# Gate and up products of layer 1 over ten steps in place of eight, hidden quantisation from step ten

### Which function is being tuned?

```python
def fp4_quant_dequant(x):            # blocks of 16 along the last dim
    scale = jnp.maximum(jnp.max(jnp.abs(xb), -1, keepdims=True) / 6.0, 1e-12)
    idx = jnp.searchsorted(_MID, jnp.abs(xb / scale))
    return _GRID[idx] * jnp.sign(xb) * scale
def fp4_linear(x, w):
    return jnp.einsum('bsk,nk->bsn', fp4_quant_dequant(x), fp4_quant_dequant(w))

# _L1_attn_ref: q, k, v per head, then
scores = jnp.where(causal, jnp.einsum('bhtc,bhkc->bhtk', q, k) * scale, -jnp.inf)
out = jnp.einsum('bhtk,bhkc->bhtc', jax.nn.softmax(scores, axis=-1), v)   # then o_proj
# _L1_ffn_ref: H, I = 128, 352
h = silu(fp4_linear(x, w_gate)) * fp4_linear(x, w_up)
y = fp4_linear(h, w_down)

xn = _layernorm(x)
x = x + _L1_attn_ref(xn, ...) + _L1_ffn_ref(xn, ...)
```

### What was edited?

The tiles of the gate and up products are dealt out by `t * 10 // 16`, which gives two, two, one, two, one, two, two, one, two and one tile to steps 0 to 9. The quantisation starts at step 10, so each hidden transpose comes in step t + 13 and each down product in step t + 14. POOL rounds a unit in the same distance behind DVE as before. The second bank pair of the row maxima stays pB up to step 9 and becomes pC from step 10 on. Three waits are new: the transposes of the first maxima wait for the tiles of step 8, the tile of step 9 waits for the copy of these maxima, and the first transposed scores wait for the maxima of step 9.

```diff
--- before.py
+++ after.py
@@ -48,7 +48,8 @@
 STEPS = PAIRS1 + LAG + 5
 BLOCKS = PAIRS1 // 2
 VALUE_PARTS = (((0, 0, 256),), ((0, 256, 512),), ((1, 128, 512),), ((2, 256, 512),), ((3, 384, 512),))
-QUANT_AT = UNITS
+GATED = [[t for t in range(TILES) if t * LAG // TILES == k] for k in range(LAG)] + [[]] * 64
+QUANT_AT = LAG
 TILE_AT = QUANT_AT + 3
 PT_AT = (0, 640, 1024, 512)
 Q_PARTS = (0, 0, 1, 1, 0, 2)
@@ -232,7 +233,7 @@
         def max_pair(k, p):
-            return (pA, pC if k >= UNITS else pB)[(3 * k + p) % 2]
+            return (pA, pC if k >= LAG else pB)[(3 * k + p) % 2]
         PHASES = ((0, 512), (512, 1024), (1024, 1280))
@@ -436,8 +437,9 @@
             maxima_in_parts(0)
             for e in range(PAIRS1):
-                if e % 2 == 0 and e // 2 < UNITS:
-                    quantised_hidden(e // 2)
+                u = (e + LAG - QUANT_AT) // 2 - 1
+                if e % 2 == 0 and 0 <= u < UNITS:
+                    quantised_hidden(u)
                 if e % 8 == 6 and e // 8 + 1 < BATCH:
                     maxima_in_parts(e // 8 + 1)
                 slot = pT1[:, e % PT_SLOTS, :, :].rearrange("p a (k c) -> p (a k) c", c=P)
@@ -666,14 +668,13 @@
             for k in range(STEPS):
                 e = k - LAG
                 probs = 0 <= e < PAIRS1
-                for i in range(2) if k < UNITS else ():
-                    t = 2 * k + i
+                drain_maxima(k)
+                for t in GATED[k]:
                     act.wait_ge(s("gu_ps"), t + 1)
                     if t >= 2:
                         act.wait_ge(s("up_mul"), t - 1)
-                    act.activation(sg[:, i, :], (pC, pE)[i][:, 0, 0:I1], ACT.Silu).then_inc(s("silu_done"), 1)
-                drain_maxima(k)
+                    act.activation(sg[:, t % 2, :], (pC, pE)[t % 2][:, 0, 0:I1], ACT.Silu).then_inc(s("silu_done"), 1)
                 drain_values(e)
                 for p in exponentials_causal(e) if probs else ():
                     if p == 1:
@@ -1021,9 +1022,9 @@
                                               ALU.add).then_inc(s("down_added"), 1)
                         if i != 1:
                             quantise(k, p)
-                        if i >= 2 and k < UNITS:
-                            hidden_values(2 * k + i - 2)
-                if k == UNITS:
+                        for t in GATED[k][i - 2:i - 1] if i >= 2 else ():
+                            hidden_values(t)
+                if k == LAG:
                     dve.wait_ge(s("up_mul"), TILES)
                     dve.memset(pE[:, 0, :], 0.0).then_inc(s("pv_zero"), 1)
@@ -1464,6 +1465,8 @@
                     b = k // 8 - 1
                     pe.wait_ge(s("nm_l"), b + 1)
+                    if b == 0:
+                        pe.wait_ge(s("up_mul"), GATED[k][-1] + 1)
                     if e >= 6:
                         pe.wait_ge(s("on_done"), (e - 4) // 2)
                     for i in range(TPB):
@@ -1486,18 +1489,19 @@
 
                 for u in range(5):
-                    if u in (1, 3) and k < UNITS:
-                        t = 2 * k + u // 2
+                    for t in GATED[k][u // 2:u // 2 + 1] if u % 2 else ():
                         if t >= 2:
                             pe.wait_ge(s("up_mul"), t - 1)
+                        if k > 8:
+                            pe.wait_ge(s("nmT_done"), 1)
                         bank = (pC, pE)[t % 2]
                         lhs = xqT[:, t // TPB, (t % TPB) * P:(t % TPB + 1) * P]
                         pe.matmul(bank[:, 0, 0:I1], lhs, wguT[:, 0:I1], start=True, stop=True)
                         pe.matmul(bank[:, 1, 0:I1], lhs, wguT[:, I1:2 * I1], start=True, stop=True).then_inc(s("gu_ps"), 1)
                     if maxima and u % 2 == 0:
                         p = u // 2
-                        if k == UNITS and p == 0:
+                        if k == LAG and p == 0:
                             pe.wait_ge(s("up_mul"), TILES)
                         if 3 * k + p >= 2:
                             pe.wait_ge(s("m_done"), 4 * k + (-1, 0, 1)[p])
@@ -1514,7 +1518,9 @@
                             elif e == TAIL:
                                 pe.wait_ge(s("e_done"), 6 * e)
                                 pe.wait_ge(s("m_done"), 4 * PAIRS1)
-                            elif 6 * e + 2 * p + a >= 2:
+                            if e == 0:
+                                pe.wait_ge(s("m_done"), 4 * LAG)
+                            if e < TAIL and 6 * e + 2 * p + a >= 2:
                                 pe.wait_ge(s("e_done"), 6 * e + 2 * p + a - 1)
                             key_scores(e, p, a)
                     if u == 2:
```

### Where does the old version spend its time?

One profiled execution on the slowest core, in us unless ns is written; L12 is line 12 of the kernel. 1 busy time (PEld: TensorE's weight loads), 2 busy tenths in 40 slices (PEclk: granted clock), 3 DMA queues, 4 the chain that ended last, 5 costly groups with the idle time before them and its releaser, 6 DMA issues.

```text
span 756.0 us, 12294 instructions
## 1 busy us (share of the span) xinstructions
PE 648.7 (86%) x4633; PEld 371.6 (49%) x4633; DVE 558.3 (74%) x880; ACT 441.6 (58%) x719; POOL 329.5 (44%) x272
## 2 busy tenths in 40 slices
PE   3549999997799958999997889865988999999785
PEld 2126666766444536667766545433432444444232
DVE  5898999997355469999997247785899889857211
ACT  3838899997212258999997213343224556556673
POOL 5444666663003066666663132522004666542341
PEclk9968999999999989999999989996995899999898
DMA  6500000000000000000000000143200000000000
GB/s 183 145 0 2 1 1 1 2 1 1 1 1 0 0 2 1 1 2 2 1 2 1 2 0 1 42 127 93 75 0 4 1 3 2 1 4 2 32 15 15
DMA packets 17190, 14.51 MB, mean 19 GB/s; under 512 B 6210, under 2 KB 15212, under 8 KB 17132
## 3 DMA queue, kind: packets, MB, share of 16 engines
q1 hardware_dynamic: 17132, 13.73, 6.4%
HBM read 6.19 MB, written 1.05 MB: 10 GB/s over the span
## 4 chain that ended last, share of the span: by engine, by line
PE 42%; DVE 6%; issue 5%; ACT 3%; POOL 3%; SPq 1%; DMA 1%; ACTq 0%; POOLq 0%; DVEq 0%
PE pE L1427 5%; PE pB L1407 3%; PE pC L1281 3%; PE pB L1237 2%; PE pE L1320 2%; PE pA L1383 2%; PE pC L1202 1%; PE pA L1213 1%; PE pE L1206 1%; PE pA L1387 1%; SPq L323 1%; PE pB L1291 1%; PE pE L1262 1%; PE pA L1305 1%; PE pA L1306 1%
## 5 line engine op out<-in xcount | busy, mean ns | idle before, releaser
L372 POOL TENSOR_TENSOR arena<-arena 128x512 f32<-128x512 f32 x64 | 85.3, 1354 | 116.8 <-ACT arena L585 63.1
L381 POOL TENSOR_TENSOR rn<-ss,mhalf 128x16 f32<-128x16 f32 x32 | 104.8, 3275 | 14.5 <-DVE ss L869 11.5
L662 ACT ACTIVATE arena<-pB 128x512 f32<-128x512 f32 x132 | 64.2, 525 | 36.5 <-PE pB L1407 36.3
L446 POOL TENSOR_SCALAR_AFFINE_SELECT arena<-arena 128x256 f32<-128x256 f32 (+1 forms) x96 | 45.8, 502 | 81.4 <-ACT arena L662 57.5
L1281 PEld LDWEIGHTS pC<-arena 128*128 128x128 f32 x512 | 60.5, 193 | 17.2 <-ACT arena L545 17.1
L1281 PE MATMUL pC<-arena 128*128 128x128 f32 x512 | 65.9, 282 | 2.7 <-ACT arena L545 2.6
L1237 PE MATMUL pB<-identf,arena 128*128 128x128 f32 x256 | 37.6, 293 | 25.3 <-DVE arena L905 24.5
L1427 PE MATMUL pE<-arena 128*9 128x256 f32 (+2 forms) x640 | 50.5, 394 | 8.5 <-POOL arena L446 4.6
L1014 DVE TENSOR_REDUCE nm<-pA 128x2 f32<-128x1024 f32 (+1 forms) x64 | 51.0, 817 | 7.2 <-PE pA L1387 6.9
L541 ACT ACTIVATE arena<-pB 64x512 f32<-64x512 f32 x64 | 37.9, 592 | 31.0 <-PE pB L1237 30.5
L522 ACT ACTIVATE arena<-pC,b1e_sb 128x512 f32<-128x512 f32 (+1 forms) x24 | 16.4, 683 | 60.0 <-PE pC L1202 60.0
(11 more groups left out here) (238 smaller groups left out, 1517.4 us busy)
## 6 DMA issues: line engine op xcount, KB each, us to landing
arena<-arena SPq DMA_DIRECT2D x48, 128.0 KB, 2.4
arena<-wqkv SPq DMA_DIRECT2D x2, 768.0 KB, 5.2
x_tok<-x SPq DMA_DIRECT2D x4, 256.0 KB, 3.9
out<-lru_out SPq DMA_DIRECT2D x4, 256.0 KB, 2.3
arena<-w SPq DMA_DIRECT2D x2, 341.0 KB
rope_sb<-rope SPq DMA_DIRECT2D x1, 512.0 KB, 5.1
arena<-wo SPq DMA_DIRECT2D x2, 256.0 KB
arena<-nmT SPq DMA_DIRECT2D x24, 8.0 KB
```

The source lines that it names most:

```text
L372: pool.tensor_tensor(ropeA[:, v].rearrange("p (h d) -> p h d", h=HEADS), raw[:, g % 2, v].rearrange("p (h d) -> p h d", h=HEADS), table[:, ...
L381: pool.tensor_tensor(rn[:, g % 2, :], ss[:, g % 2, :], mhalf[:, :], ALU.pow).then_inc(s("rn_done"), 1)
L446: pool.affine_select(v, v, [[0, v.shape[1]], [1, P]], ALU.is_ge, zero, base=0, channel_multiplier=-1).then_inc(s("e_masked"), 1)
L662: act.activation(slot[:, a, lo:hi], pB[:, a, 0:hi - lo], ACT.Exp).then_inc(s("e_done"), 1)
```

### How long did it take before?

| what | us |
|---|---|
| time, median of 3 (lowest to highest) | 752.4 (751.57 to 760.14) |
| the profiled execution: own time, span in the profile | 757.74, 756.0 |
| PE busy | 648.7 (86%) |
| DVE busy | 558.3 (74%) |
| ACT busy | 441.6 (58%) |
| POOL busy | 329.5 (44%) |

### What happened to the run time?

Change in run time: +0.39%.

The changed kernel takes 760.84 us (median of 22 runs) against 758.58 us (22 runs) before, a ratio of 1.0039 with a 95% interval of 1.002 to 1.0058: about 3 us slower by the ratio, 2.3 us by the medians. (One of the 22 runs before took 1218.95 us and is left out of the ratio.) The median of three that stood before the prediction, 752.4 us, was low for this kernel: two of those three are the lowest of the 22.

A forecast was written before the change was run, and what follows sets the result against it. PE and DVE were nearly full in steps 0 to 7, DVE alone bound steps 8 and 9, PE steps 27 to 29. A 2 to 4 us gain and 3 us loss cancel within 2 us: 751 us, range 746 to 756.5.

The forecast's parts named there:

- The late cost: Steps 27 to 29, PE full: two down products of 0.86 us and two sets of transposes of about 0.6 us cost 3 us.
- Step 8 starts 1.7 us earlier: Steps 0 to 7: three steps with one tile take about 3.5 us, not 4.04 us, so step 8 starts some 1.7 us earlier.
- The transposes of the first maxima start where they did: Step 8: transposes wait for its last multiply and start at 565.2 to 565.5 us against 565.34, so step 10 starts unchanged.
- A gain of 2 to 4 us behind step 10: Behind step 10: DVE has no quantisation left over, PE lacks two tiles' transposes and down products in steps 11 to 13; 2 to 4 us.
- DVE alone bounds steps 8 and 9: Steps 8 and 9: DVE alone bounds, busy 13.18 of 14.10 us, while PE has 5.4 us free.
- The clock: Before step 10: PE's clock staying high wins 2 to 3 us more; staying low for longer is the strongest way to slower, 769 us.
- The level: Whole kernel: a forecast time of 751 us, with a range of 746 to 756.5 us.

The follow-up runs named there:

- the shift alone: Changed kernel with the gate and up products dealt into the first eight steps again, quantisation still from step 10: 760.10 us, ratio 1.002 to the kernel before.

### Why was the prediction wrong?

The main cause of the measured outcome: the change moves the PE work of two token tiles out of steps 11 to 13 of layer 1's pipeline and into steps 27 to 29. (A step begins with its first scores on PE; starts are counted from step 1.) In steps 27 to 30 PE bounds (busy for 23.43 of 23.43 us at full clock), and they grow from 20.21 to 23.43 us. Leaving out just that work for the last two tiles brought them back to 20.56 us, and the kernel from 760.84 to 758.36 us, the level of before (758.58 us, and 759.52 us in the runs beside it). The front, which was to pay for it, pays nothing: both kernels start step 12 at the same time, 49.37 and 49.38 us after step 1. There the later quantisation gains what the spread of the gate and up products loses: with these products put back into eight steps step 12 came at 47.27 us, with the quantisation put back to step 8 alone at 51.68 us.

- **The late cost, right.** The prediction put 3 us on steps 27 to 29, from two down products of 0.86 us and two sets of transposes of 0.6 us. The traces show 3.2 us, in every kernel that starts quantising at step 10, and 0.0 us in the one that starts at step 8.
- **Step 8 starts 1.7 us earlier, right by luck.** It came 1.74 us earlier. The prediction took this from three steps with one tile at 3.5 us in place of 4.04 us, as if DVE's work alone set their length. Two of them, steps 2 and 4, took 3.88 us and gave 0.17 us each: PE and DVE hand the banks to each other in turn, and in step 3 the first scores waited 0.95 us for a maximum, while DVE had stood idle for 0.17 us for PE in the step before. The rest, 1.41 us, came in step 7, which took 5.38 us before and 3.97 us changed. Before, the first scores of step 8 had to wait for the last multiply of step 7; the changed kernel has moved this wait to step 10. The prediction doesn't speak of it.
- **The transposes of the first maxima start where they did, wrong by 1.33 us.** This is the step that failed. The prediction let step 8 take 4.04 us and the transposes wait for its last multiply, as if this multiply ended with the step's 4.04 us. It ended 5.28 us after the first scores of the step, since DVE runs behind PE; it ended as late in every earlier step with two tiles, in the kernel before too. So the transposes came 5.43 us after the start of step 8 and not 4.04 us. Step 10 starts when the DMAs that pack these maxima have landed, 6.5 us behind the transposes, and so came 1.17 us later than before. With the gate and up products left in eight steps the transposes had no multiply to wait for, and step 10 came 0.94 us earlier than before instead.
- **A gain of 2 to 4 us behind step 10, too large.** Steps 10 and 11 gave 1.16 us, as DVE had no quantisation left from step 9 (busy for 8.38 us there, where it was 10.61 us). That only repays the late start. In steps 12 and 13 the missing PE work is worth nothing of its own once the clock is up, because DVE bounds them in the changed kernel (11.75 of 11.82 us). The first pair of traces shows 1.7 us in steps 12 to 14, but that is the kernel before at a low clock: its second trace needs 17.39 us there, the changed kernel 17.57 and 17.59 us.
- **DVE alone bounds steps 8 and 9, read from too long a stretch.** The 14.10 us that the prediction read take in the end of step 7 and a part of step 10. Steps 8 and 9 themselves took 9.03 us, with DVE busy for 8.21 us and PE for 4.90 us.
- **The clock, half right.** The clock did stay high longer before step 10 (a mean of 0.98 in steps 8 and 9 against 0.66). Won by it was nothing: there PE waited for DVE and DMAs. The fall came with the wait before step 10, and steps 10 and 11 ran at 0.50 in both kernels.
- **The level.** The predicted 751 us was counted from a median of three. With 22 runs the kernel before stands at 758.58 us, so the range of 746 to 756.5 us would have missed it without any change. As a difference the forecast was -1.4 us, between -6.4 and +4.1 us, and 2.3 to 3 us more was measured: inside that width, on the other side of zero.

The two halves of the change nearly add up in the traces. At the start of step 12 the spread with the old quantisation is 2.30 us late against before, the later quantisation with the old dealing 2.11 us early, and both together are level with it. At the back only the later quantisation costs, 3.2 us. The times (0.32%, 0.20% and 0.39% slower, each to about 0.25%) are too coarse for this. Each of these kernels also has the wait that was moved from step 8 to step 10, and no run has that by itself.

Two things stay open. Steps 25 and 26 took 13.4 us in both traces of the changed kernel and 12.1 to 12.5 us in the traces whose quantisation starts at step 8. Step 26 waits for the packing of the third batch, whose last DMA landed 3.5 us after its issue in the changed kernel against 1.93 us. It landed late, after 3.1 to 3.6 us, in all four traces of kernels with both the spread and the shift; but with the shift alone these steps took 11.79 us, so no cause is shown. If it belongs to the change, it is 1.0 to 1.3 us of the loss, and no term of the prediction's sum. And the part from step 31 to the end varies by 1.0 to 1.2 us between two traces of one kernel, which can hide effects of that size.

### What carries over to other kernels?

Work that is moved later in a software pipeline is paid by what bounds the step that receives it, not by what it leaves: check both ends of the shift, and count the loss in full where that engine has no idle time. A gain before a fixed chain (here transposes, copy, six DMA issues, landing) reaches the end only if the head of that chain moves earlier; find the instruction that starts it and what it waits for, and take the end of that from the trace: here the last multiply of a step ended 5.28 us after the step had begun on PE, though a new step began every 4.04 us. And before reading a few microseconds out of one pair of traces, trace both kernels twice.

### What did the runs show of the hardware?

TensorE's clock, in the kernel before, stood at 0.50 of full (1.2 of 2.4 GHz) from before step 10 until about 20 us into it in one trace, and rose some 7 us sooner after step 10 in another of the same kernel. With it the start of step 15 moved from 68.62 to 66.76 us after step 1. In the changed kernel without the last two tiles, which is the same up to step 26, it stayed at 0.50 until 66.3 us after step 1, so long that step 14 took 7.50 us in place of 5.75 us and step 15 started at 69.61 us. The Trainium skill says in "TensorE: Matmul & The Clock Gate", Part 1, that "the default state is throttled, and activity releases the throttle", and that the moment of the rise differs by 0.5 us either way from run to run. In these traces it differs too, but by 7 us between two of the same kernel. By the first statement alone one would expect the rise once PE is at work again; here PE was busy for 9.50 of the 10.68 us of steps 10 and 11 and the clock did not rise in them.

The part ahead of the pipeline, where the instructions are the same in all eight traces, put step 1 anywhere from 530.96 to 535.56 us. That spread of 4.6 us is larger than the effect of the change, while steps 27 to 30 repeat within 0.01 us.

Six DMAs of 8 KB that one queue issued back to back, mostly 0.64 us each, landed 1.9 us after the last issue wherever else the chains of waits show it, and after 3.1 to 3.6 us for the third batch in four of the eight traces.
